# Decoder layer on eight cores: every score unit paired with another, ternary steps moved between VectorE and GpSimd, first weights loaded in halves

## What was changed

Waves SS and TT are added: the first item's S units and the last item's T units go two by two, each pair with one unit on each half of the array's rows. The product `wU` and the difference `wC` of the ternary steps run on VectorE, with a second buffer for the difference; GpSimd keeps only the sum (`wD`). `w_second` (320 KB) is split into `w_key` (192 KB) and `w_key_late` (128 KB), `wqT` into two halves, keT and k are computed by halves, and these loads change queues. Both halves of k are copied out by ScalarE, where VectorE took one. The load of x is issued after the second shift and that of ctx after the fourth. All lists have new orders; the filler matmuls ahead of the tail go from 8 to 14 and from 3 to 8.

```diff
+WAVES = {"SS": "SS", "W": "ST", "TT": "TT"}
...
 PE_ORDER = """
-ckv:0@6 keT@7 q:0:0@0 q:0:1 k:0@2 veff@6 S:0@4 S:1@0 S:2@2 ckv:1@7 S:3@4 S:4@0 S:5@2 ckv:2@6 q:1:0@4 M:0@7 M:1@6 q:1:1 k:1@0
...
-YT:8 M:6@6 W:23:17@0,2 PV:9@6 PV:10@7 YT:9 T:18@4 M:7@6 YT:10 T:19@2 PV:11@7 ctxmax@6 YT:11 T:20@0 T:21@4 T:22@2 PV:12@6
-T:23@0 PV:13@7 YT:12 YT:13 PV:14@6 PV:15@7 YT:14 YT:15 xoT@6
+ckv:0@6 keT:0@7 q:0:0@0 keT:1@6 k:0:0@2 q:0:1 k:0:1 ckv:1@7 SS:0:1@4,2 k:1:0@0 k:1:1 ckv:2@6 SS:2:3@4,0 q:1:0@2 q:1:1
+SS:4:5@4,0 k:2:0@2 wS:0:0@7 M:0@6 k:2:1 q:2:0@4 wS:0:1@6 q:2:1 M:1@7 wS:1:0@6 W:6:0@2,0 veff@7 wS:1:1@6 W:7:1@4,0 V:0@2
...
+YT:6 W:20:14@4,0 YT:7 ctxmax@6 W:21:15@2,0 PV:8@7 M:6@6 W:22:16@4,0 YT:8 PV:9@6 W:23:17@2,0 PV:10@7 V:3@4 YT:9 YT:10 M:7@6
+PV:11@7 TT:18:19@0,2 YT:11 TT:20:21@4,0 PV:12@6 PV:13@7 TT:22:23@2,4 YT:12 YT:13 PV:14@6 YT:14 PV:15@7 YT:15
...
 POOL_ORDER = """
-wU:0 wC:0 wU:1 wC:1 wU:2 wC:2 res:0 wU:3 wC:3 wU:4 wC:4 res:1 rs:0 own rs:1 res:2 wU:5 wC:5 rs:2 xoT cq rs:3
+wD:0 wD:1 res:0 rs:0 own xoT res:1 rs:1 wD:2 wD:3 wD:4 res:2 cq rs:2 wD:5 rs:3
...
-START_FILL, END_FILL, TAIL_FILL = 12, 8, (3, 6)
+START_FILL, END_FILL, TAIL_FILL = 12, 14, (8, 6)
...
             sp.dma_start(xT[:, :, tok(0)], xT_in[0]).then_inc(ld["xT0"], 16)
-            sp.dma_start(w_second[:], w_second_in).then_inc(ld["w_second"], 16)
+            for m in range(2):
+                sp.dma_start(wqT[:, m], w_query_in[m]).then_inc(ld[f"w_query{m}"], 16)
...
             act.dma_start(wdT[:], w_latent_in).then_inc(ld["w_latent"], 16)
-            act.dma_start(wqT[:], w_query_in).then_inc(ld["w_query"], 16)
+            act.dma_start(w_key[:], w_key_in).then_inc(ld["w_key"], 16)
+            act.dma_start(w_key_late[:], w_key_late_in).then_inc(ld["w_key_late"], 16)
             act.dma_start(w_third[:], w_third_in).then_inc(ld["w_third"], 16)
...
-                if kind == "wU":
-                    pool.wait_ge(wss_done, n + 1)
-                    pool.wait_ge(won_done, n + 1)
-                    nc.gpsimd.tensor_tensor(w_on[:, n % 2], w_on[:, n % 2], w_signed[:, n % 2], ALU.mult).then_inc(wsel_done, 1)
-                elif kind == "wC":
-                    pool.wait_ge(wsel_done, n + 1)
-                    if n:
-                        pool.wait_ge(wtern_done, n)
-                    nc.gpsimd.tensor_tensor(w_delta[:], w_on[:, n % 2], w_sb[:, n], ALU.subtract).then_inc(wdelta_done, 1)
+                if kind == "wD":
                     pool.wait_ge(wdelta_done, n + 1)
-                    nc.gpsimd.tensor_tensor(w_sb[:, n], w_sb[:, n], w_delta[:], ALU.add).then_inc(wtern_done, 1)
+                    nc.gpsimd.tensor_tensor(w_sb[:, n], w_sb[:, n], w_delta[:, n % 2], ALU.add).then_inc(wtern_done[n], 16)
...
+                elif kind == "wU":
+                    dve.wait_ge(wss_done, n + 1)
+                    dve.wait_ge(won_done, n + 1)
+                    nc.vector.tensor_tensor(w_on[:, n % 2], w_on[:, n % 2], w_signed[:, n % 2], ALU.mult).then_inc(wsel_done, 1)
+                elif kind == "wC":
+                    dve.wait_ge(wsel_done, n + 1)
+                    if n >= 2:
+                        dve.wait_ge(wtern_done[n - 2], 16)
+                    nc.vector.tensor_tensor(w_delta[:, n % 2], w_on[:, n % 2], w_sb[:, n], ALU.subtract).then_inc(wdelta_done, 1)
...
+                elif kind in WAVES:
+                    wave = [(which, unit, take(pe, (which, unit))) for which, unit in zip(WAVES[kind], at)]
+                    for which, unit, _ in wave:
+                        (ready_for_scores if which == "S" else ready_for_shifted)(unit)
                     for j in range(2):
                         for c in range(2):
-                            s_mask(n, k, j, c)
...
+                            for which, unit, k in wave:
+                                (s_mask if which == "S" else t_mask)(unit, k, j, c)
+                    for g in range(4):
+                        for which, unit, k in wave:
+                            if g < products(which, unit):
+                                for j in range(2):
+                                    (s_score if which == "S" else t_score)(unit, k, j, g)
```

More of the change, by code:

```diff
@@ L64 @@
 """.split()
 ACT_ORDER = """
[L67 to L70, removed]
@@ L71 @@
-yT:14 yT:15 xoT
+ckv:0 keT:0 keT:1 k:0:0 k:0:1 q:0 ckv:1 k:1:0 k:1:1 ckv:2 wA:0 q:1 wA:1 k:2:0 neg:0 k:2:1 wS:0:0 wS:0:1 q:2 neg:1 wS:1:0
+exp:0 veff wA:2 wS:1:1 exp:1 V:0 ckv:3 exp:2 wA:3 wS:2:0 wS:2:1 exp:3 yT:0 wS:3:0 neg:2 exp:4 q:3 wS:3:1 k:3:0 exp:5 yT:1
+neg:3 k:3:1 exp:6 yT:2 wA:4 exp:7 wA:5 yT:3 exp:8 V:1 wS:4:0 exp:9 V:2 yT:4 wS:4:1 exp:10 neg:4 dist:0 exp:11 yT:5 wS:5:0
+wS:5:1 neg:5 exp:12 yT:6 xoT exp:13 yT:7 exp:14 exp:15 yT:8 cq neg:6 exp:16 yT:9 dist:1 exp:17 yT:10 V:3 neg:7 yT:11 exp:18
@@ L72 @@
+exp:19 exp:20 exp:21 yT:12 dist:2 yT:13 exp:22 exp:23 yT:14 yT:15
 """.split()
 DVE_ORDER = """
[L75 to L78, removed]
@@ L79 @@
-norm:15 gs:13 gs:14 nrm:2 gs:15 sta:3 cq2 nrm:3
+q:0 max:0 max:1 max:2 max:3 q:1 max:4 max:5 q:2 wB:0 wO:0 wT:0 max:6 wU:0 wC:0 max:7 wB:1 wO:1 wT:1 max:8 q:3 wU:1 max:9 wC:1
+wB:2 max:10 wO:2 norm:0 wT:2 max:11 wB:3 wO:3 wT:3 wU:2 max:12 norm:1 wU:3 max:13 norm:2 cmax:0 max:14 norm:3 cmax:1 cmax:2
+max:15 sta:0 max:16 norm:4 wB:4 max:17 wO:4 norm:5 far:0 wB:5 own nrm:0 max:18 wO:5 cmax:3 max:19 cspread norm:6 max:20
+norm:7 ctxmax max:21 sta:1 wC:2 max:22 norm:8 wC:3 max:23 norm:9 norm:10 wT:4 wU:4 wC:4 wT:5 wU:5 norm:11 wC:5 cq1 far:1
@@ L112, in plan_banks @@
     for (kind, *n), banks in PE_STEPS:
[L113 to L116, removed]
+        if kind in WAVES:
+            for which, unit, k in zip(WAVES[kind], n, banks):
+                use((which, unit), k, 2)
+        elif kind == "V":
             use((kind, *n), banks[0], 2)
-        elif kind == "q":
+        elif kind in ("k", "q"):
             if n[1] == 0:
@@ L135, with layer @@
 HIDDEN_PE = (("hi", 0), ("sq", 0), ("hi", 1), ("mid", 0), ("sq", 1), ("hi", 2), ("mid", 1), ("lo", 1), ("sq", 2), ("lo", 0), ("mid", 2), ("lo", 2))
-START_FILL, END_FILL, TAIL_FILL = 12, 8, (3, 6)
-def layer(nc, x, xT_in, ctx_in, bias, flags_in, w_latent_in, w_query_in, w_second_in, w_third_in, w_in, out):
+START_FILL, END_FILL, TAIL_FILL = 12, 14, (8, 6)
+def layer(nc, x, xT_in, ctx_in, bias, flags_in, w_latent_in, w_query_in, w_key_in, w_key_late_in, w_third_in, w_in, out):
     with ExitStack() as stack:
@@ L147, in layer @@
         wdT = sb("wdT", [P, CC, NL])
-        wqT = sb("wqT", [P, CC, C])
-        w_second = sb("w_second", [P, CC * NL + CC * C])
+        wqT = sb("wqT", [P, 2, CC, P])
+        w_key = sb("w_key", [P, CC * NL + CC * P])
+        w_key_late = sb("w_key_late", [P, CC * P])
         w_third = sb("w_third", [P, CC * NL + CC * C])
         split = lambda w: (w[:, 0:CC * NL].rearrange("p (c l) -> p c l", c=CC), w[:, CC * NL:].rearrange("p (c n) -> p c n", c=CC))
-        (wuk_sb, wq_sb), (wuv_sb, woT) = (split(w) for w in (w_second, w_third))
+        (wuk_sb, wq_first), (wuv_sb, woT) = (split(w) for w in (w_key, w_third))
+        wq_sb = wq_first, w_key_late[:].rearrange("p (c n) -> p c n", c=CC)
         xT = sb("xT", [P, CC, B * T])
         x_sb = sb("x_sb", [P, NT, C])
-        keT = sb("keT", [P, C])
+        keT = sb("keT", [P, P])
         veff = sb("veff", [P, C])
@@ L259, in layer @@
         neg_cleared = sem("neg_cleared")
-        keT_full, veff_full, ckv_full, k_full, V_full = (sem(f"{n}_full") for n in ("keT", "veff", "ckv", "k", "V"))
+        keT_full, veff_full, ckv_full, V_full = (sem(f"{n}_full") for n in ("keT", "veff", "ckv", "V"))
+        k_full = [sem(f"k{m}_full") for m in range(2)]
         q_full = [sem(f"q{m}_full") for m in range(2)]
@@ L323, in layer @@
         wdelta_done = sem("wdelta_done")
-        wtern_done = sem("wtern_done")
+        wtern_done = [sem(f"wtern{c}_done") for c in range(NW)]
         amax_spread = sem("amax_spread")
@@ L400, in _ @@
             sp.dma_start(xT[:, :, tok(0)], xT_in[0]).then_inc(ld["xT0"], 16)
-            sp.dma_start(w_second[:], w_second_in).then_inc(ld["w_second"], 16)
+            for m in range(2):
+                sp.dma_start(wqT[:, m], w_query_in[m]).then_inc(ld[f"w_query{m}"], 16)
             sp.wait_ge(ld["xT0"], 16)
             sp.dma_start(xT[:, :, tok(1)], xT_in[1]).then_inc(ld["xT1"], 16)
-            sp.dma_start(xT[:, :, tok(2)], xT_in[2]).then_inc(ld["xT2"], 16)
             sp.wait_ge(ld["xT1"], 16)
[L406 to L409, removed]
+            for b in range(2, B):
+                sp.dma_start(xT[:, :, tok(b)], xT_in[b]).then_inc(ld[f"xT{b}"], 16)
             for kind, u in SP_STEPS:
@@ L422, in _ @@
                         sp.dma_start(q_sb[16 - 16 * v:P:32, v, b, 1, 0:P], shift(2 + v, 0, P)).then_inc(shift_second[b], 16)
-                if u == 2:
+                if u == 1:
+                    for n in range(B):
```

(54 more changed lines are left out.)

53 lines of the change are left out of this document (11 added, 42 removed).

## What the kernel has to compute

```python
k_eff, v_eff = Wq.T @ Wuk, Wuv.T @ Wo.T          # per head
c_kv, q = x @ Wdkv.T, x @ Wq.T
attn = softmax(causal(q @ k_eff @ c_kv.T / sqrt(16)))   # 16 heads, B=4, T=256
y = (attn @ c_kv) @ v_eff
x = layernorm(x + y)
# fp8 fake quantization with one scale for the whole of x and one for the whole of ctx
x = layernorm(x + (fp8(x) @ fp8(ctx)) + bias)
# ternary weights, scale = mean |w| over groups of 64, in bf16
w_hat = clip(round(w / scale), -1, 1) * scale;  w = w + (w_hat - w)
h = silu(x @ w_gate.T) * (x @ w_up.T)
x = layernorm(x + rms_norm(h) @ w_proj.T)
```

## The kernel as it stood

| | before |
|---|---|
| time of the profiled execution | 148.81 us |
| its span on the slowest core (core 6) | 147.0 us |
| spans of the 8 cores | 136.5 to 147.0 us, mean granted clock 0.955 to 0.875 |
| busy: PE, DVE, ACT, POOL | 122.5, 99.5, 66.6, 62.6 us |
| chain that ended last: PE, DVE, DMA, issue | 62%, 14%, 8%, 6% |
| GpSimd ternary steps L469, L474, L476 | 12.9, 12.9, 12.8 us for six each |
| granted clock in the slices of 3.7 us | 5 or 6 tenths about 58 to 66 us and 103 to 118 us, mostly 9 or more elsewhere |
| T units of the last item on PE | 95.67 to 111.18 us |

### Profiler output for the unedited kernel

How to read it: one execution, slowest core, us unless ns; L and a number is a source line. 1 busy time by engine, 2 the same in 40 slices (tenths; PEclk the granted TensorE clock), 3 DMA queues, 4 the chain that set the end, 5 groups by cost and what they waited for, 6 DMA issues and landing times.

```text
span 147.0 us, 3284 instructions; the slowest of 8 cores (136.5 to 147.0 us)
## 1 busy us (share of the span) xinstructions
PE 122.5 (83%) x1303; PEld 71.9 (49%) x1303; DVE 99.5 (68%) x201; ACT 66.6 (45%) x121; POOL 62.6 (43%) x61
## 2 busy tenths in 40 slices
PE   5779999949999994797789978899999963689960
PEld 2345656535456552445445544565743421259940
DVE  4904766746367898667899998877952597641762
ACT  4025061825975972554766367557453251012710
POOL 6110010100960883943069699903899002100831
PEclk9999999987999999559999999999555598557996
DMA  4766887530000019000000000000000000000001
GB/s 59 226 198 130 107 218 187 83 69 0 4 0 4 4 21 308 1 0 4 0 3 4 1 4 0 6 4 1 4 0 0 0 4 0 0 0 4 0 0 36
DMA packets 4799, 6.24 MB, mean 42 GB/s; under 512 B 464, under 2 KB 4016, under 8 KB 4784
## 3 DMA queue, kind: packets, MB, share of 16 engines
q1 hardware_dynamic: 3888, 3.80, 9.6%
q0 software_dynamic: 464, 1.58, 6.7%
q10 hardware_dynamic: 432, 0.66, 1.4%
HBM read 7.41 MB, written 0.13 MB: 51 GB/s over the span
## 4 chain that ended last, share of the span: by engine, by line
PE 62%; DVE 14%; DMA 8%; issue 6%; ACT 5%; POOL 1%; SPq 1%; POOLq 0%; ACTq 0%; DVEq 0%
PE psum L929 11%; PE psum L1055 7%; PE psum L912 6%; PE psum L933 6%; DMA w_second<-in_w_second 5%; PE psum L993 5%; PE psum L944 5%; PE psum L1109 5%; DVE neg_max L710 4%; PE psum L921 3%; PE psum L1063 3%; DMA kq<-negT 3%; ACT probs L589 3%; PE psum L948 3%; PE psum L977 2%
## 5 line engine op out<-in xcount | busy, mean ns | idle before, releaser
L589 ACT ACTIVATE probs<-psum 128x1024 f32<-128x1024 f32 x24 | 24.6, 1023 | 30.8 <-PE psum L944 21.8
L710 DVE TENSOR_REDUCE neg_max<-psum 128x4 f32<-128x1024 f32 x16 | 19.5, 1220 | 10.0 <-PE psum L929 9.9
L469 POOL TENSOR_TENSOR w_on<-w_on,w_signed 128x1024 bf16<-128x1024 bf16 x6 | 12.9, 2150 | 24.3 <-DVE w_signed L783 13.3
L944 PE MATMUL psum<-kq 32*128 32x256 f32 x128 | 21.9, 467 | 0.0
L929 PE MATMUL psum<-kq 32*128 32x256 f32 x128 | 20.0, 433 | 0.0
L912 PE MATMUL psum<-mask_b,ident_b 64*64 64x256 bf16 (+2 forms) x96 | 11.7, 290 | 9.6 <-DVE neg_max L710 2.6
L1055 PE MATMUL psum<-probs,v_aug 128*32 128x256 f32 (+1 forms) x256 | 16.5, 393 | 0.0
L713 DVE TENSOR_REDUCE neg_max<-psum 128x8 f32<-128x1024 f32 x8 | 9.8, 1220 | 6.6 <-PE psum L933 6.6
L929 PEld LDWEIGHTS psum<-kq 32*128 32x128 f32 x128 | 11.9, 201 | 4.0 <-issue 3.3
L944 PEld LDWEIGHTS psum<-kq 32*128 32x128 f32 x128 | 12.9, 217 | 1.6 <-issue 1.2
L474 POOL TENSOR_TENSOR w_delta<-w_on,w_sb 128x1024 bf16<-128x1024 bf16 x6 | 12.9, 2143 | 0.5
(11 more groups left out here) (142 smaller groups left out, 230.4 us busy)
## 6 DMA issues: line engine op xcount, KB each, us to landing
w_sb<-in_w_ffn POOLq DMA_DIRECT2D x3, 512.0 KB, 7.5
xT<-in_xT SPq DMA_DIRECT2D x4, 256.0 KB, 5.0
x_sb<-in_x SPq DMA_DIRECT2D x4, 256.0 KB, 5.9
ctx_sb<-in_ctx SPq DMA_DIRECT2D x4, 256.0 KB, 3.5
w_second<-in_w_second SPq DMA_DIRECT2D x1, 320.0 KB, 7.2
w_third<-in_w_third ACTq DMA_DIRECT2D x1, 320.0 KB, 7.4
wqT<-in_w_query ACTq DMA_DIRECT2D x1, 256.0 KB, 5.7
kq<-negT SPq DMA_DIRECT2D x16, 2.0 KB
```

Of the source, the lines that this page charges most:

```text
L469: nc.gpsimd.tensor_tensor(w_on[:, n % 2], w_on[:, n % 2], w_signed[:, n % 2], ALU.mult).then_inc(wsel_done, 1)
L589: nc.scalar.activation(dst, src, ACT.Exp, scale=SCALE).then_inc(exp_done, 1)
L710: nc.vector.tensor_reduce(to, src.rearrange("p (j v t) -> p j v t", j=2, v=2), AX_X, ALU.max, negate=True).then_inc(max_done, 1)
L944: ins = nc.tensor.matmul(bank(k + j)[:, T * v:T * (v + 1)], k_sb[rows, v, b, m, 0:P], q_sb[rows, v, b, m], start=False, stop=True, skip_gr ...
```

## Measured

The edit saved 4.2% of the run time.

The changed kernel took 143.94 us (median of 4 runs, 143.59 to 144.89) beside 150.69 us for the kernel before (149.62 to 151.40). The ratio is 0.9579, with a 95% interval of 0.9462 to 0.9697.

The account below looks back on a forecast made before the run. TensorE was taken to bound most of the span, working with half its rows at the two ends; 150.2 - 2 - 3.5 + 0.2 gave about 145 us, range 140.5 to 149.5 us.

Parts of the forecast that it names:

- 2 us at the start: First item's six S units: pairing removes some 4 us of TensorE work, partly hidden by VectorE's maxima; 2 us gain counted.
- 3.5 us at the end: Last item's six T units: three fewer turns remove 5 to 6 us, part given back; 3.5 us gain counted.
- nothing in the middle: Between the two ends: VectorE's added and lost work comes out about even, so no gain or loss was counted.
- added passes: VectorE in the middle: twelve more bf16 passes of about 0.68 us each, 8.2 us.
- less contention: VectorE's bitwise pass in the middle: its 1.24 us mean is probably contention, which should ease with less GpSimd work.
- VectorE even in sum: VectorE in the middle: 8.2 us of passes against about 4 us of k copies lost and eased contention, about even.
- The first key product: At the start: key weights in halves let it begin up to 1 us earlier than 8.70 us.
- give part back: Last item's T units: ScalarE's six exponentials and the PSUM banks they free reduce the 5 to 6 us saving.
- the danger: Slowest core's clock: fuller array use brings longer low-clock stretches, about 152 us; chance 0.08 for slower by over 1%.
- the added fillers: Filler matmuls on TensorE: free where it would wait anyway, elsewhere up to 0.5 us; 0.2 us in the sum.

## Looking back

### Why the prediction had the time and not the reasons

**The total was right by luck: 145 us was predicted and 143.94 us measured.** The terms behind it were not right: 2 us at the start and 3.5 us at the end from paired score units, and nothing in the middle. They failed in opposite directions and made up for each other.

**Main cause.** What made the changed kernel faster is the move of two of three ternary passes per weight chunk from GpSimd to VectorE, together with the orders and loads made for that division; the pairing of score units was not needed for it. Taken out of the changed kernel altogether, pairing left 141.9 us, against 143.1 us with it and 150.3 us for the kernel before on the same chip. The move of the passes alone, in the kernel before, gave 146.7 us from 150.6 us (one execution each; 145.7 us as the median of all four): 3.9 us, about half of the 8.4 us that all but the pairs gave. Put back on GpSimd in the changed kernel, the passes made it 148.1 us (one execution; 150.6 us as the median of all four). How the other half splits among orders, loads, k copies and fillers was not tried.

Where the time was lost is seen on the slowest core: the kernel before has stretches in which TensorE ran at the lower of its two clock levels (1.2 instead of 2.4 GHz). These are the clock rows of the slowest core, before (core 6, 147.0 us) and after (core 0, 142.3 us), 40 slices each, in tenths of full speed:

```profile
PEclk9999999987999999559999999999555598557996
PEclk9999999985699999999999999999999569987997
```

Mean granted clocks of 0.875 and 0.934 over these spans come, by estimate, to 37 and 19 us at the lower level. Of the 4.7 us between the two spans, 2.0 us lie between the first exponential and the last maximum (59.7 and 57.7 us), 1.9 us from there to the last exponential (17.5 and 15.6 us) and 1.8 us behind it (35.7 and 33.9 us), while the first exponential came 1.0 us later. How much of each is the clock, and how much is shorter waiting, was not separated. In the mean of the eight cores the span went only from 141.8 to 140.3 us, and to 138.5 us without pairs.

**How the passes mattered.** This is one place in the kernel before, core 0, on its timeline (start us, us, idle before in brackets):

```profile
48.90 2.19 POOL L476 TENSOR_TENSOR w_sb<-w_sb,w_delta 128x1024 bf16<-128x1024 bf16 x1
49.02 2.35 DVE L778 TENSOR_SCALAR w_signed<-w_sb 128x1024 uint16<-128x1024 uint16 x1
...
51.89 1.21 DVE L710 TENSOR_REDUCE neg_max<-psum 128x4 f32<-128x1024 f32 x1
...
53.20 0.27 PE L912 MATMUL psum<-mask_b,ident_b 64*64 64x256 bf16 x1 [1.68 <-issue]
...
56.12 0.39 PE L912 MATMUL psum<-mask_b,ident_b 64*64 64x256 bf16 x1 [1.17 <-DVE neg_max L710]
```

and the same pass at the same place with the passes moved (maximum and waits behind it included):

```profile
49.99 0.41 DVE L770 TENSOR_SCALAR w_signed<-w_sb 128x1024 uint16<-128x1024 uint16 x1
50.32 0.68 DVE L782 TENSOR_TENSOR w_on<-w_abs,w_scale 128x1024 bf16<-128x1024 bf16 x1
50.92 1.21 DVE L702 TENSOR_REDUCE neg_max<-psum 128x4 f32<-128x1024 f32 x1
...
55.79 0.27 PE L913 MATMUL psum<-mask_b,ident_b 64*64 64x256 bf16 x1 [1.24 <-DVE neg_max L702]
```

A bitwise pass of 0.41 us took 2.35 us and ended 0.28 us after the GpSimd pass beside it. The maximum behind it came 5.7 us after the one before it, where it came 3.1 us after with the passes moved. TensorE sat idle for 1.68 us, until 0.1 us after that maximum ended, and then for 1.17 us, and its clock fell at 56.0 us (0.83 over 50 to 60 us here, 0.69 to 0.96 on six of eight cores). With the passes moved the second idle spell is still there (1.24 us), the first is not, and the clock did not fall. That the two idle spells together let the clock fall is argued from this and not shown by itself. Core 0 is also the fastest core of its execution (136.5 us); the slowest has its own stretch at 59 to 66 us. That such a stretch costs time is seen between cores: from the first exponential to the last maximum those with one of 3.4 us took 57.7 to 57.8 us and those with 6.8 us took 58.6 to 60.1 us; with the passes moved seven cores had none and took 56.9 to 57.5 us. The Trainium skill ("SBUF — State Buffer", section "Who interferes with whom") says that VectorE and GpSimd share one pair of ports, that a VectorE instruction in a two-port mode, which `tensor_scalar` can enter, contends for it, and that the later one blocks fully. The 2.35 us of the pass that began 0.1 us behind a 2.19 us GpSimd pass agree.

**"Nothing for the middle" was the step that failed most.** The prediction gave the moved passes no gain. It had the parts: added passes, less contention, VectorE even in sum. That sum was right (99.5 us before, 98.9 us after), though by terms that offset each other: the twelve added passes were priced at 8.2 us and took 10.8 us, and the bitwise pass was not alone in growing shorter. Wrong was to read no gain from an even sum: what counted was the hold-up ahead of single maxima, and what the clock did after it. With the move alone the stage from the first exponential to the last maximum went from 58.6 to 57.0 us in the median of cores. In the whole change it came only to 58.2 us in the median (57.7 us on the slowest core, where it was 59.7 us), and to 64.0 us with the passes put back on GpSimd. By the move alone, in the mean of the eight cores the span went from 141.8 to 139.0 us; 1.4 us of that lie in this stage and 0.7 us between the last maximum and the last exponential. What made the slowest core's 3.9 us in the compared executions is not shown: the slowest core of the profiled one (145.3 us, where it was 147.0 us) still had the low-clock stretch of the start.

**"2 us at the start" did not come from the pairs.** Removing TensorE work by pairs was right in itself (16 products in 1.15 us where 8 took 1.13 us), but the six maxima ended at 26.4 us on the slowest core after and at 24.8 us before. With the S units of the changed kernel run one by one it took 143.5 us, as with pairs. The median core had its first exponential at 33.2 us before and 33.0 us after; only the latest one came earlier (39.9 and 35.1 us), as the kernel before has two cores with a low clock in the start. The first key product, expected up to 1 us earlier, started 0.6 us earlier and moved no later event.

**"3.5 us at the end" did not come either.** From the last maximum to the last exponential it was 15.2 us before (17.5 us on the slowest core), 15.6 us after, and 15.6 us in the changed kernel with its T units unpaired (142.2 us in all, two executions). On the slowest core after, VectorE is busy 18.3 of the 20 us from 90 to 110 us, and on the chain that ended last its ternary passes and the quantization of ctx stand where TensorE's T units stood. ScalarE's list waits 3.1 us at the distance step for VectorE's means, and behind that step stand a y copy and the last two exponentials, as its timeline on the slowest core after shows:

```profile
102.91 0.39 ACT L529 ACTIVATE yT_sb<-psum 128x256 f32<-128x256 f32 x1 [0.20 <-PE psum L1041]
106.39 0.91 ACT L601 ACTIVATE distance<-y_sb,neg_mean 128x256 f32<-128x256 f32 x2 [3.10 <-DVE neg_mean L740]
107.20 0.36 ACT L529 ACTIVATE yT_sb<-psum 128x256 f32<-128x256 f32 x1
107.47 1.93 ACT L589 ACTIVATE probs<-psum 128x1024 f32<-128x1024 f32 x2
```

The prediction priced ScalarE and the banks as what would give part back, not VectorE's list. Where VectorE was less full, in the kernel before, T pairs did shorten the stage, by 0.7 us (14.5 us); the moved passes alone, with lone T units, made it 14.7 us.

**The clock was named as the danger and became better.** The prediction feared that fuller use of the array brings longer low-clock stretches. On the slowest core they became shorter (an estimated 19 us where it was 37). The rows give no single rule for a fall. Many falls came after idleness. In the changed kernel with pairs TensorE idled 3.7 of 16 us (14 to 30 us, slowest core) and the clock then fell on seven of eight cores, after TensorE had worked 0.4 to 1.9 of the 4 us before the fall; with its S units unpaired it was busy 15.7 to 16.0 of 16 us, and the clock fell on none there. In the kernel before the falls between 53 and 65 us, on all eight cores, came after 1.7 to 2.4 us of work in 4 us. The Trainium skill ("TensorE: Matmul & The Clock Gate", section "Part 1: The HAM clock gate", the "warmup" mystery) states that the low level is the default and that activity releases it; these rows agree. Other falls came while TensorE was busy: on core 3 of the kernel before at 17.0 us after 3.8 of 4 us, and on its slowest core at 103.5 us after 3.7 of 4 us. And in the kernel before with S pairs alone TensorE idled 3.0 to 4.5 of 16 us, and the clock stayed up from 14 to 40 us on seven of eight cores.

**What pairs did in the old kernel.** There they gave 144.0 us from 150.9 us (two executions each). With T pairs alone it was 146.8 us from 150.3 us (one each), and with S pairs alone 146.8 us, the median of four executions that spread from 144.7 to 150.3 us. With S pairs the start's long low stretch is on no core: no first exponential after 32.6 us, and after 35.5 us with pairs at both ends, where two of eight cores had it at 39.7 and 39.9 us. With T pairs the end's is gone: 14.5 to 14.6 us on all cores, where the slowest core before had 17.5 us. Both ends are serial TensorE work, on which a low clock costs double (2.08 instead of 1.16 us for the same products). The long stretch of the start is also on no core in the changed kernel without S pairs (none of 16 cores in two executions), but in full on one of eight, and in part on two, when only the passes were moved. So something in the new orders, loads or k copies does what the pairs do here, and the gains do not add: 6.9 us by pairs alone, 3.9 us by the passes alone, 6.8 us by the whole change.

**Left open.** What lets the clock fall in the start of the kernel before is not settled. On cores 3 and 5 TensorE was busy 4.00 and 3.92 of the 4 us from 14 to 18 us, when it fell (0.87 and 0.89 in that stretch), and the six other cores, busy 3.80 to 4.00 us, kept it. The orders, the loads and the k copies were not tried one by one, nor were the added fillers, which the prediction priced at 0.2 us. The passes alone rest on one execution to compare on either side, though the ranges of all of them do not overlap (144.8 to 147.2 and 148.5 to 153.7 us).

### What to carry to other kernels

On a multi-core kernel whose cores differ by several per cent in granted clock, look first at where the slowest core is slow, and price a change also by which low-clock stretch it removes, not only by the work that it takes off the mean core. A GpSimd pass that overlaps VectorE passes can cost at the consumer behind VectorE, as in this kernel; moving it to VectorE can be free even when the sum of busy time says it is full. And test each part of a bundle by taking it out: here the part with the plainest saving, paired matmuls, was the one that the final kernel did not need.

### What the runs showed of the hardware that was not expected

The clock row of a core shows single stretches at about half speed, and where they fall goes with the core's span. This is core 3 of the kernel before; 40 slices of 3.6 us, in tenths of full speed:

```profile
PEclk9999855558999999996999999999999999569997
```

The four slices of 5, from 18.2 to 32.7 us, are the serial start, in which 16 products of 32x128 took 2.08 us instead of 1.16 us; the stage from first maximum to first exponential took 24.2 us on this core and 16.3 us on core 0 of the same execution.

A GpSimd pass over 128x1024 bf16 took 2.12 us and the same product on VectorE 0.69 us when undisturbed; beside GpSimd work VectorE's took up to 2.43 us in the changed kernel. So the contention did not go away with the move; there was less GpSimd work left to meet (62.6 us before, 38.7 us after).
